# Rotary projections in units of 256 weight columns over tokens held in SBUF, rotated from PSUM by VectorE

**Trace summary.** How to read it: one execution, slowest core, us unless ns; L and a number is a source line. 1 busy time by engine, 2 the same in 40 slices (tenths; PEclk the granted TensorE clock), 3 DMA queues, 4 the chain that set the end, 5 groups by cost and what they waited for, 6 DMA issues and landing times. The chain is left out here.

```text
span 4055.5 us, 49825 instructions; the slowest of 8 cores (4028.6 to 4055.5 us)
## 1 busy us (share of the span) xinstructions
PE 2844.2 (70%) x13952; PEld 1321.0 (33%) x13952; DVE 2081.6 (51%) x2925; ACT 1909.5 (47%) x3532; POOL 1061.5 (26%) x1716
## 2 busy tenths in 40 slices
PE   1445034745736776676767767669989899999998
PEld 1222011322313333333333333334434344444444
DVE  5788203414414444666666666650015985584660
ACT  3222013524525445988989888871123333414221
POOL 0000594182281111222232323220000022040133
PEclk9667576877978888988899999889999999999999
DMA  8875876686676554010100000004222135243254
GB/s 260 274 246 188 167 77 134 170 117 171 166 105 167 162 159 135 11 38 11 38 12 22 27 22 12 12 4 92 59 73 76 50 90 167 89 143 89 86 171 146
DMA packets 339775, 429.47 MB, mean 106 GB/s; under 512 B 155185, under 2 KB 245810, under 8 KB 326194
## 3 DMA queue, kind: packets, MB, share of 16 engines
q1 hardware_dynamic: 210738, 304.57, 25.6%
q0 software_dynamic: 128768, 121.70, 14.6%
HBM read 375.82 MB, written 81.79 MB: 113 GB/s over the span
## 5 line engine op out<-in xcount | busy, mean ns | idle before, releaser
L865 ACT ACTIVATE eb<-psE 128x1024 bf16<-128x1024 f32 (+7 forms) x768 | 585.1, 770 | 21.2 <-PE psE L803 14.6
L799 PE MATMUL psE<-kg,qh 128*128 128x512 bf16 (+3 forms) x1280 | 372.6, 379 | 309.3 <-ACT eb L865 279.4
L1187 PE MATMUL psU<-fxq,upw 128*128 128x512 bf16 x2048 | 464.2, 381 | 21.2 <-DMA upw<-wu_h 21.1
L652 PE MATMUL psP<-xns,wqst 128*128 128x512 bf16 x2048 | 469.7, 394 | 0.0
L1227 PE MATMUL psD<-dnw,K 128*128 128x512 fp8e4 x2048 | 450.4, 382 | 17.2 <-ACT gb L1294 8.5
L723 DVE TENSOR_TENSOR m1b<-Xc,ctab 128x512 f32<-128x512 f32 x160 | 110.6, 691 | 489.2 <-ACT Xs L696 279.1
L1381 POOL TENSOR_TENSOR gb<-gb,fsx 128x512 f32<-128x512 f32 x64 | 93.4, 1459 | 988.7 <-ACT gb L1294 952.6
L876 ACT ACTIVATE P<-eb,R 128x128 bf16<-128x128 bf16 (+15 forms) x256 | 307.2, 1200 | 61.2 <-DVE eb L919 52.0
L928 DVE COPY PT<-psPT 128x1024 bf16<-128x1024 bf16 (+7 forms) x384 | 193.0, 530 | 257.8 <-PE psPT L814 248.7
L652 PE MATMUL psP<-xns,wkst 128*128 128x512 bf16 x512 | 120.9, 396 | 284.9 <-ACT Xs L696 167.1
L1311 DVE TENSOR_TENSOR fW<-fW 128x1024 f32<-128x1024 f32 x32 | 39.2, 1225 | 510.9 <-ACT fW L1249 509.4
(11 more groups left out here) (156 smaller groups left out, 4874.6 us busy)
## 6 DMA issues: line engine op xcount, KB each, us to landing
wst<-wupT POOLq DMA_DIRECT2D x32, 1024.0 KB, 10.8
wst<-wdnT POOLq DMA_DIRECT2D x32, 1024.0 KB, 7.6
xns<-xnT_h SPq DMA_DIRECT2D x256, 128.0 KB, 4.2
w<-wupT SPq DMA_DIRECT2D x64, 512.0 KB, 5.1
w<-wdnT SPq DMA_DIRECT2D x64, 512.0 KB, 5.6
upw<-wu_h SPq DMA_DIRECT2D x128, 256.0 KB, 2.7
dnw<-wd_h SPq DMA_DIRECT2D x64, 512.0 KB, 4.4
xt<-x SPq DMA_DIRECT2D x16, 1024.0 KB, 11.8
```

The costliest lines, as they stand in the source:

```text
L652: op = e.matmul(psP[n % 4][:, :], w[:, col + ec * 128:col + (ec + 1) * 128], xns[xp][:, ec * 512:(ec + 1) * 512], start=(ec == 0), stop=(e ...
L799: op = e.matmul(psE[c][:, b4 * 128:(b4 + k) * 128], qp[:, c * T + qt * 128:c * T + (qt + 1) * 128], kp[:, col:col + k * 128], start=True, ...
L865: e.activation(eb[c][t % (4 - c)][:, b * 128:(b + nb) * 128], psE[c][:, 0:nb * 128], AF.Exp, scale=ISQ, accum_out=Za[:, a:a + 1]).then_inc ...
L1187: op = e.matmul(psU[n % 2][:, :], upw[n % 3][:, f, :], xq[:, f, :], start=(f == 0), stop=(f == 15))
```

**Old kernel.**

| | us |
|---|---|
| time, median of 3 runs | 4041.53 (4040.4 to 4042.81) |
| the profiled execution's own time | 4057.06 |
| its span, slowest core (core 0) | 4055.5 |
| spans of the 8 cores | 4028.6 to 4055.5 |
| busy over the span: PE, DVE, ACT, POOL | 2844.2, 2081.6, 1909.5, 1061.5 |

**Reference program.**

```python
xn = _layernorm(x, axis=-1)                      # 2048 tokens x 2048 per core
q = rope((xn @ Wq).reshape(b, s, 16, 256))       # pairs (2j, 2j+1): re*cos - im*sin, re*sin + im*cos
k = rope((xn @ Wk).reshape(b, s, 4, 256))
v = (xn @ Wv).reshape(b, s, 4, 128)              # k and v are repeated for 4 query heads each
energy = einsum('bqhad,bkhad->bahqk', q.reshape(b, s, 16, 2, 128), k.reshape(b, s, 16, 2, 128))
scores = softmax(causal(energy) / sqrt(128))
diff = softmax(causal(scores[:, 0] - lam * scores[:, 1]))
att = rmsnorm(einsum('bhqv,bvhd->bqhd', diff, v)) * 0.2
s = att.reshape(b, s, 2048) @ Wo
# hbitlinear: Hadamard transform, 8-bit activations, weights rounded to -1, 0, 1 (w_up 4096x2048, w_down 2048x4096)
g = silu(hbitlinear(square(relu(hbitlinear(xn, w_up))), w_down))
return x + s * g
```

**Change tried.** The projection stage is written anew. The 20 heads of q and k become 20 units of 256 columns, on the host ordered as 128 even columns, then 128 odd ones, so that one PSUM tile holds all first elements of the pairs and the next tile, at the same partitions, all second ones. A unit's weights are four transfers; four units have buffers. All 2048 tokens are loaded once and stay in SBUF. The outer loop is over units, the inner one over the 4 chunks. VectorE multiplies both PSUM tiles by cosine and sine, and adds and subtracts the products; ScalarE does not touch q or k. A unit is stored in one transfer. v is made with tokens on the partitions, so that it needs no transposes, and stays in SBUF for attention. The ternary tiles have rings of four; a tile of w_up is now 512 rows x 256 columns (it was 256 x 512). Attention loads k and q out of the new layout. The core of the diff (removed lines of the projection are those of the listing above):

```diff
+def _units(wq, wk):
+
+    out = []
+    for gr in range(KVH):
+        for w in [wk[:, gr * 256:(gr + 1) * 256]] + [wq[:, h * 256:(h + 1) * 256]
+                                                     for h in range(4 * gr, 4 * gr + 4)]:
+            w = np.concatenate([w[:, 0::2], w[:, 1::2]], axis=1)
+            out.append(w.reshape(16, 128, 256).transpose(1, 0, 2))
+    return np.ascontiguousarray(np.stack(out))
...
-    qT_h = dt("qT_h", [128, H * 2 * T], BF16, "Internal")
-    kT_h = dt("kT_h", [128, KVH * 2 * T], BF16, "Internal")
-    v_h = dt("v_h", [128, KVH * T], BF16, "Internal")
+    qk_h = dt("qk_h", [20, 128, 2, T], BF16, "Internal")
...
         _lambda(nc, sem, dve, locals())
         _front(nc, sem, dve, locals())
-        _project(nc, sem, dve, locals())
         with ExitStack() as pa:
+            vg = pa.enter_context(nc.sbuf_tensor("vg", [128, 16, 512], BF16))
+            _project(nc, sem, dve, vg, locals())
             attT = pa.enter_context(nc.sbuf_tensor("attT", [128, H * T], BF16))
-            _attention(nc, sem, dve, attT, locals())
+            _attention(nc, sem, dve, attT, vg, locals())
             _wo(nc, sem, attT, locals())
         _ffn(nc, sem, dve, locals())
...
-def _project(nc, sem, dve, g):
...
+def _project(nc, sem, dve, vg, g):
+    pj, fa, fb, rope, vm, ve, vl, tab, td, tc8 = (
+        sem("p_" + n) for n in ("pj", "fa", "fb", "rope", "vm", "ve", "vl", "tab", "td", "tc"))
+    ul, xl, tl, ts = ([sem(f"p_{n}{i}") for i in range(4)] for n in ("ul", "xl", "tl", "ts"))
+    st = [sem(f"p_st{i}") for i in range(2)]
+    xnT_h, qk_h, wqk, wv = g["xnT_h"], g["qk_h"], g["wqk"], g["wv"]
     rws, wu8, wd8 = (g["rwsu"], g["rwsd"]), g["wu8_h"], g["wd8_h"]
     with ExitStack() as ph:
         sb = lambda n, sh, ty=F32: ph.enter_context(nc.sbuf_tensor(n, sh, ty))
+        xn = sb("xn", [128, 16, T], BF16)
+        wu = [sb(f"wu{i}", [128, 16, 256], BF16) for i in range(4)]
+        wvs = sb("wvs", [128, 16, 512], BF16)
+        cosT, sinT = sb("cosT", [128, T]), sb("sinT", [128, T])
+        r1, r2, r3, r4 = ([sb(f"r{k}{i}", [128, 512]) for i in range(2)] for k in range(1, 5))
+        qk = [sb(f"qk{i}", [128, 2, T], BF16) for i in range(2)]
+        w32 = [sb(f"w32{i}", [128, 1024]) for i in range(4)]
+        w8i = [sb(f"w8i{i}", [128, 1024], I8) for i in range(4)]
+        w8t = [sb(f"w8t{i}", [128, 1024], W8) for i in range(4)]
+        pt = lambda n: ph.enter_context(nc.psum_tensor(n, [128, 512], F32))
+        psP = [[pt(f"psP{i}{k}") for k in range(2)] for i in range(3)]
+        psV = [pt(f"psV{i}") for i in range(2)]
+        NU, NP, NJ = 20, 80, 128
+        SLOTS = [("p", p) for p in range(8)] + [("v", i) for i in range(8)] + \
+            [("p", p) for p in range(8, NP)]
         def due(j):
+            return 1 + j * 85 // NJ
         def tile32(j):
             if j < 64:
+                a, b = j // 4, j % 4
+                src = g["wupT"][b * 512:(b + 1) * 512, a * 256:(a + 1) * 256]
+                return src.rearrange("(k p) c -> p k c", p=128), wu8[:, 2 * a:2 * a + 2, 4 * b:4 * b + 4, :]
+            a, b = (j - 64) % 4, (j - 64) // 4
+            src = g["wdnT"][b * 256:(b + 1) * 256, a * 512:(a + 1) * 512]
+            return src.rearrange("(k p) c -> p k c", p=128), wd8[:, a, 2 * b:2 * b + 2, :]
         with nc.Block() as blk:
             @blk.sync
             def _(e):
+                def tokens(c):
+                    for q in range(4):
+                        e.dma_start(out=xn[:, 4 * q:4 * q + 4, c * 512:(c + 1) * 512],
+                                    in_=xnT_h.rearrange("p (f t) -> p f t", f=16)[
+                                        :, 4 * q:4 * q + 4, c * 512:(c + 1) * 512]).then_inc(xl[c], 16)
+                def load(j):
+                    if j >= 4:
+                        e.wait_ge(td, j - 3)
+                    e.dma_start(out=w32[j % 4][:, :].rearrange("p (k c) -> p k c", k=4 if j < 64 else 2),
+                                in_=tile32(j)[0]).then_inc(tl[j % 4], 16)
                 def save(j):
                     e.wait_ge(tc8, j + 1)
+                    src = w8t[j % 4][:, :]
+                    src = src.rearrange("p (o k c) -> p o k c", o=2, k=4) if j < 64 else \
                         src.rearrange("p (k c) -> p k c", k=2)
+                    e.dma_start(out=tile32(j)[1], in_=src).then_inc(ts[j % 4], 16)
+                tokens(0)
+                e.dma_start(out=cosT[:, :], in_=g["cosd"][:, :]).then_inc(tab, 16)
+                e.dma_start(out=sinT[:, :], in_=g["sind"][:, :]).then_inc(tab, 16)
+                for c in range(1, 4):
+                    tokens(c)
+                for j in range(NJ):
+                    load(j)
+                    if j >= 4:
+                        save(j - 4)
+                for j in range(NJ - 4, NJ):
+                    save(j)
+                for i in range(4):
+                    e.wait_ge(ts[i], 16 * NJ // 4)
+            @blk.gpsimd
+            def _(e):
+                def load(u):
+                    if u >= 4:
+                        e.wait_ge(pj, 8 * (u - 3))
+                    for q in range(4):
+                        e.dma_start(out=wu[u % 4][:, 4 * q:4 * q + 4, :],
+                                    in_=wqk[u, :, 4 * q:4 * q + 4, :]).then_inc(ul[u % 4], 16)
+                load(0)
+                load(1)
+                for q in range(4):
+                    e.dma_start(out=wvs[:, 4 * q:4 * q + 4, :],
+                                in_=wv[:, 4 * q:4 * q + 4, :]).then_inc(vl, 16)
+                load(2)
+                load(3)
+                for u in range(NU):
+                    if u + 4 < NU:
+                        load(u + 4)
+                    e.wait_ge(rope, 4 * (u + 1))
+                    e.dma_start(out=qk_h[u], in_=qk[u % 2][:, :, :]).then_inc(st[u % 2], 16)
                 for i in range(2):
+                    e.wait_ge(st[i], 16 * NU // 2)
+            @blk.tensor
+            def _(e):
+                def project(p):
+                    u, c = p // 4, p % 4
+                    if c == 0:
+                        e.wait_ge(ul[u % 4], 64 * (u // 4 + 1))
+                    if u == 0:
+                        e.wait_ge(xl[c], 64)
+                    for part, free in enumerate((fa, fb)):
+                        if p >= 3:
+                            e.wait_ge(free, p - 2)
+                        for k in range(16):
+                            op = e.matmul(psP[p % 3][part][:, :], wu[u % 4][:, k, part * 128:(part + 1) * 128],
+                                          xn[:, k, c * 512:(c + 1) * 512], start=(k == 0), stop=(k == 15))
+                        op.then_inc(pj, 1)
+                def tokens_v(i):
+                    if i == 0:
+                        e.wait_ge(vl, 64)
+                    if i >= 2:
+                        e.wait_ge(ve, i - 1)
+                    for k in range(16):
+                        op = e.matmul(psV[i % 2][:, :], xn[:, k, i * 128:(i + 1) * 128], wvs[:, k, :],
+                                      start=(k == 0), stop=(k == 15))
+                    op.then_inc(vm, 1)
+                for kind, i in SLOTS:
+                    if kind == "p":
+                        project(i)
+                    else:
+                        tokens_v(2 * i)
+                        tokens_v(2 * i + 1)
+            @blk.scalar
+            def _(e):
+                def ternary(j):
+                    e.wait_ge(tl[j % 4], 16 * (j // 4 + 1))
+                    if j >= 4:
+                        e.wait_ge(tc8, j - 3)
+                    e.activation(w8i[j % 4][:, :], w32[j % 4][:, :], AF.Copy,
+                                 scale=rws[j // 64][:, :]).then_inc(td, 1)
+                j = 0
+                for s, (kind, i) in enumerate(SLOTS):
                     if kind == "v":
+                        for n in (2 * i, 2 * i + 1):
+                            e.wait_ge(vm, n + 1)
+                            e.copy(out=vg[:, n, :], in_=psV[n % 2][:, :]).then_inc(ve, 1)
+                    while j < NJ and due(j) <= s:
+                        ternary(j)
+                        j += 1
             @blk.vector
             def _(e):
+                def rotate(p):
+                    u, c, b = p // 4, p % 4, p % 2
+                    (A, B), sl = psP[p % 3], slice(c * 512, (c + 1) * 512)
+                    e.wait_ge(pj, 2 * p + 1)
+                    e.tensor_tensor(r1[b][:, :], A[:, :], cosT[:, sl], AO.mult)
+                    e.tensor_tensor(r3[b][:, :], A[:, :], sinT[:, sl], AO.mult).then_inc(fa, 1)
+                    e.wait_ge(pj, 2 * p + 2)
+                    e.tensor_tensor(r2[b][:, :], B[:, :], sinT[:, sl], AO.mult)
+                    e.tensor_tensor(r4[b][:, :], B[:, :], cosT[:, sl], AO.mult).then_inc(fb, 1)
+                    if c == 0 and u >= 2:
+                        e.wait_ge(st[u % 2], 16 * (u // 2))
+                    e.wait_ge(fb, p + 1)
```

(185 more changed lines are left out.)

10 lines of the change are left out of this document (removed).

**Effect.** Run time went down by 11.1%.

The changed kernel takes 3592.96 us (median of 4 runs, 3590.89 to 3594.82); the kernel before, run beside it, 4041.53 us (median of 3). The ratio is 0.889, interval 0.8872 to 0.8907: 449 us less.

What follows compares the result with a forecast made beforehand. The prediction took TensorE's matmuls to bound the new projection stage, with DMA as the doubt: 35 + 635 + 23 + 15 = 708 us instead of 1168, minus 460, the rest unshortened, giving 3580 us, range 3530 to 3680.

Steps and rivals of the forecast that it cites:

- the store of k behind the next group's weights: In the old projection stage, VectorE waits 208 us behind stores of k queued in GpSimd's queue behind the next group's weights.
- Start: Beginning of the new projection stage: loading tokens, tables and the first unit was estimated at 35 us.
- Matmuls: TensorE in the new projection stage: 0.226 us per matmul, about 635 us, a little less if the clock rises.
- Tail: End of the projection stage: last rotation, store and reload were to stay near 23 us.
- The margin of 15 us for DMA: Projection stage: 15 us added because estimated DMA work, 515 to 680 us, came close to TensorE's 635.
- The other side: Projection stage: ternary tiles passing singly, 9.8 us each, 1258 us for 128; kernel near 4190 us; chance of slower 0.03.

**Why the prediction was right, and where its terms were off.**

The forecast was 3580 us, in a range of 3530 to 3680, by a projection stage that falls from 1168 to 708 us while the rest stays. The kernel takes 3592.96 us; the stage measured 702.5 us and the rest the same within 1 us.

**The main cause.** TensorE stood for 499 us of the old stage and stands 69.6 us in the new one. Three waits held it: 118 us at the start for loads, 167 us at group boundaries, and 214 us at the v tiles. Most of the last two, 381 us, came from what stood in front of what in the queues: stores of k behind the next group's weight transfers in GpSimd's, ternary loads behind token loads in SyncE's, and the transposes of v right behind v's own matmuls in TensorE's. Edits to the old stage alone show the cause. With a group's weights in 11 transfers instead of 176, so that stores no longer stand behind them in GpSimd's queue, and with the token loads issued behind the ternary loads in SyncE's queue, not in front, the kernel took 3799 to 3807 us instead of 4051 to 4062. With the v transposes also moved six tiles later in TensorE's queue it took 3702 to 3716 us, and the stage 815 us. These edits alone, which leave the three copies, the reloaded tokens, the transposes and the rings of two in place, bring 353 of the 465 us that the stage lost: the 381 us of waits became 75, the start's 118 became 99, and the matmuls cover 622 us where they covered 652, as the granted clock rose from 0.82 to 0.95 on average.

**Where the other 113 us lie.** Between that kernel's stage and the new one, 30 us are the start (a wait of 99 against 70 us) and 75 us are waits for ScalarE that still reached TensorE through four PSUM tiles. The rest is some 10 us for the v transposes themselves and for the clock (0.95 against 1.00 in the steady part), less a tail that is 2 us longer in the new kernel. Of the 75 us, 58 come right behind the two bursts in which a group's 11 packed transfers of 512 KB are issued at once; behind the first of them SyncE's queue took 22 us to issue four token loads, and the ternary load after them came late. The new kernel fetches weights by units of four transfers of 256 KB and loads no token twice; it also has six PSUM tiles for q and k where four served all, ternary rings of four, and a v without transposes. No run undoes one of these in a way that tells which takes away the 75 us, so that stays open.

**What did not count.** The rotation straight out of PSUM looked like the heart of the change. With one ScalarE copy for each tile put back in the new kernel (the old one made three) it took 3599 to 3617 us, and TensorE waited 0.9 us for ScalarE in the stage. With ternary rings of two instead of four the new kernel took 3600 to 3612 us, at the same ratio to the kernel before, 0.889.

**The terms of the sum.** The forecast named the store of k behind the next group's weights, and that was right. It did not name what made TensorE sit behind ScalarE at each v tile, the largest single wait; since it took the whole of the waiting out, the sum did not suffer.
- Start: 35 us were forecast, and 61 us measured (69.9 us until matmuls run without a gap, less 9 us of work). Of the weights the term counted the first unit alone, and it gave no working. But GpSimd's queue issues the weights of four units and of v, 20 transfers, within 11 us, the second chunk of tokens stands behind the two tables in SyncE's queue, and the DMA engines are full: a share of 0.96 in that stretch. No run shows how the 26 us divide between these.
- Matmuls: 635 us were forecast, at the old stage's 0.226 us each, and 612 measured, at 0.217 us: the granted clock went from 0.82 to 1.00, the 2.4 GHz level, as the gaps closed. The forecast had called this "a little less".
- Tail: 23 against 29 us. The margin of 15 us for DMA was not needed: the queues took 537 us of all engines, inside the forecast 515 to 680 us, and after the start no matmul of the stage waited for them.

So the errors of +26, -23, +6 and -15 us nearly cancel; the close hit of the sum is partly luck. The mechanism that the forecast named, stores behind weights, is shown, but it made 167 of the 499 us of waits; the 214 us at the v tiles went by causes that it did not name.

**The other side.** Had ternary tiles passed one at a time, at 9.8 us each, the kernel would have been slower. That did not come: ScalarE did wait 274 us for ternary loads, but the 128 tiles were spread over a stage that TensorE sets, and even rings of two kept up.

**What to carry to other kernels.**

When an engine seems to wait for another's copies, follow the chain to its root before making the copies cheaper: here the copies of q and k were innocent, and the root was a store, or a load, that stood in an issue queue behind transfers nobody needed yet. Order each queue by when the data is needed, and give a block's first consumer in an in-order engine (here the transposes of v) some tiles of distance from its producer. Edits of this kind are to be made together: one alone gave 126 us and another 60 to 110, both about 250, since a wait removed lets the next one show.

**What the runs showed of the hardware.**

Packing the weights made the issuing cheap (176 transfers of about 0.94 us became 11 of 0.62 us on GpSimd), yet the first matmul came only 18 us sooner: with 182 instructions on GpSimd in 109 us the DMA share was 0.94, with 22 it was 1.00. The Trainium skill, "DMA: Bandwidth & Descriptors", section "Rules for kernel authors", says of many small transfers to coalesce them into a large one, as under 64 KB one pays mostly overhead. The trace agrees for the issue time, and shows that the start was bound elsewhere.

Two issuing queues did not keep two streams apart: with packed weights, the waits of ScalarE for loads of another queue rose from 244 to 298 us, the longest from 17 to 41 us; the two longest ended 27 and 32 us after the last transfer of a burst of weights was issued. The same page of the Trainium skill, section "Issuing engines are not separate DMA queues", says that transfers of all issuing engines interleave on the same 16 DMA engines; the trace agrees with that.

In the profiled execution of the changed kernel, with all 8 cores in the same stage, the granted clock was 0.99 to 1.00 on every core from 500.77 to 1104 us, 603 us, at 0.217 us for a matmul of 512 columns on core 6.
